# An fp32 transformer layer on one core: another order for the first projection groups and for the last weighted sums, and two operations moved in the rotary stage

## The chip, the cores and the metric

The kernel runs on one core of a Trainium2 chip. The metric is the device time of one execution in microseconds; lower is better. Three runs of the kernel before are shown, and one more execution was taken with the profiler.

## The reference, cut to what matters

The layer has 2 x 1024 tokens of 512 features, 32 heads of 16 and an inner width of 1792.

```python
xq, xk, xv = x @ wq.T, x @ wk.T, x @ wv.T          # 32 heads of 16
xq, xk = rotary_pos_emb(xq), rotary_pos_emb(xk)    # all pairs turn by the same angle, the position
probs = softmax(causal(xq @ xk.T * 16 ** -0.5))
x = layernorm(x + (probs @ xv) @ wo.T)
nx = rmsnorm(x) * ln_w
x = layernorm(x + (silu(nx @ gate_w.T) * (nx @ up_w.T)) @ down_w.T)
```

## The kernel before, in words

Every engine has a program of its own, written out by hand; the engines meet only through counting semaphores. An engine's instructions run in the order of its program, so an instruction that waits holds back all that stand behind it. The exact fp32 products are made of parts: each operand is split into a high part (`*_hi`, type fp32r, a cast on ScalarE) and a low part (`*_lo`, the rest, a subtraction on VectorE or GpSimd), and `product` (L1256) issues three matmuls, hi x hi, lo x hi and hi x lo.

**Rotary stage.** The tokens come in four blocks of 512 (`tb` 0 to 3). For each block TensorE makes four groups `g` (two of queries, two of keys), each of two halves (even and odd elements) in a pair of PSUM banks, `proj_ps[g % 2]`. A half is `project_half` (L1264): four quarters `k` of the contraction times three matmuls, 12 matmuls of 128 x 512. Then come four value tiles, `project_v` (L1281), 12 matmuls each, alternately in banks 4 and 5. The order of blocks 0 and 1 is at L1396; blocks 2 and 3 (L1415) mix in score products. Of the first block, quarter `k` of the weights and of x are loaded in turn on the SP queue (L402 to L404), cast on ScalarE (L788 to L791) and subtracted on VectorE (L943 to L947). The key weights (L792 to L794, L948 to L951), the cosine and sine tables (L407, L408), the value weights (L409; cast at L796, low part at L1010) and x of the next block follow on the same queue.

A group that TensorE has finished is rotated on VectorE: `rotary_terms` (L953) multiplies both PSUM banks by cosine and sine in four instructions (L958 to L961) and gives the banks free (`proj_free`); `rotary_sums` (L965) adds the terms, which lie in SBUF, in two (L968, L969). ScalarE casts the result, `rotated_hi` (L804, L807), GpSimd subtracts the cast from it, `rotated_lo` (L609, L615; one SBUF tile less another), and the SP queue stores the parts (L474). After a value tile ScalarE copies its bank to SBUF, `v_out` (L797, L801), which gives the bank free (`v_free`) for the tile after next. ScalarE's order in blocks 0 and 1 (L809 to L817) is: rotated part 0, the casts of the next block's x (L786), rotated parts 1 and 2, value copy 0, rotated part 3, value copies 1 to 3. VectorE's order (L1004 to L1013) has the low part of the value weights behind group 1 of block 0, and two low parts of the next block's x (L940) behind group 1 and two behind group 2.

**Attention**, 32 steps of two heads, is not touched.

**Feed-forward.** For each block of 512 tokens, 14 steps over the inner width. `gate_up` (L1469) makes the gate and up products of 128 inner features (24 matmuls), ScalarE applies silu (L890) and casts the down weights (L894), and VectorE's `hidden` (L1135) multiplies (L1139), splits the result (L1142, L1144) and makes the low part of the down weights (L1149). `down` (L1483) adds the step's share to the four output tiles `y_ps` (banks 0 to 3), 12 matmuls. TensorE runs `gate_up(i)` and then `down(i - 1)`; the parts have two buffers, taken in turn. In the last block the last `down` (L1530) counts each tile, and VectorE's end (L1233 to L1251) does for each tile of 128 tokens the residual sum (L1246), the statistics (L1084, L1087) and, one tile later, the norm (L1240). GpSimd makes 1/sqrt(variance) for each tile (L773, L774, the second with `pow`), and SP stores each tile (L579 to L582).

Of the kernel before, what the change touches and what calls it, by code (L numbers as in the profile page):

```python
# [24 lines left out]
P = 128  # L25
# [17 lines left out]
PAIRS_BATCH = HEADS // 2  # L43

# [103 lines left out]
def layer_kernel(nc, x, xT, wqT, wkT, wvT, woT, ln_w, gateT, upT, downT, cos, sin, out):  # L148
    ctx = ExitStack()
    with ctx:  # L150
# [22 lines left out]
        norm_sb = fixed("norm_sb", [P, 7, ST])  # L173
        mhalf, var_eps, rstd1, ms_eps, rms, var_eps2, rstd2 = (norm_sb[:, n, :] for n in range(7))
# [101 lines left out]
        d_lo.append(Place(nc, O_AT)("d_lo1", [P, DIM], F32R))  # L276
        DOWN_AT = TOP - IT * DIM * 4
# [6 lines left out]
        proj_ps = [bank[0:2], bank[2:4]]  # L284
# [6 lines left out]
        gate_ps, up_ps = bank[4], bank[5]  # L291

# [85 lines left out]
        out_ready = sem("out_ready")  # L378
        out_stored = [sem(f"out_stored{r}") for r in range(2)]
# [20 lines left out]
        def _(sp):  # L400
# [179 lines left out]
            for s in range(ST):  # L580
                sp.wait_ge(out_ready, ST * n + s + 1)
                sp.dma_start(out_tiles[:, n * ST + s, :], res[n % 2][:, s, :]).then_inc(out_stored[n % 2], 16)  # L582
# [5 lines left out]
        def _(pool):  # L588
# [6 lines left out]
            pool.sem_inc(down_done, 1)  # L595
            nc.gpsimd.memset(mhalf, -0.5)
            nc.gpsimd.memset(ident[:], 0.0).then_inc(setup_done, 1)
            pool.wait_ge(setup_done, 1)
# [171 lines left out]
            for s in range(ST):  # L770
# [4 lines left out]
                    .then_inc(rstd2_done, 1)  # L775


        @block.scalar
        def _(act):
# [29 lines left out]
            for tb in range(NBLK - 2):  # L809
                for g in range(4):  # L810
                    if g == 3:
                        v_out(tb, 0)
                    rotated_hi(tb, g)
                    if g == 0:
                        x_hi_of(tb + 1)
                for s in range(1, ST):
# [70 lines left out]
            def silu_of(n, i, r):  # L887
# [3 lines left out]
                at_least(act, down_done, n * FFN_STEPS + i)  # L891
# [39 lines left out]
            silu_of(NBLK - 1, IT - 1, 1)  # L931
# [3 lines left out]
        def _(dve):  # L935
# [17 lines left out]
            def rotary_terms(tb, g):  # L953
                cos_j, sin_j = (t[:, tb % 2 * BLK:(tb % 2 + 1) * BLK] for t in (cos_sb, sin_sb))
                use = tb * 4 + g
                even, odd = proj_ps[g % 2]
# [47 lines left out]
            for tb in range(NBLK - 2):  # L1004
                for g in range(4):
# [6 lines left out]
                    if 1 <= g < 3:  # L1012
                        x_lo_of(tb + 1, (2 * g - 2, 2 * g - 1))  # L1013
# [121 lines left out]
            def hidden(n, i, r):  # L1135
# [5 lines left out]
                at_least(dve, down_done, done)  # L1141
# [89 lines left out]
            hidden(NBLK - 1, IT - 1, 1)  # L1231

            n = NBLK - 1  # L1233
            dve.wait_ge(rstd2_done, n)
            dve.wait_ge(out_ready, ST * n)

            def last_norm(s):
                dve.wait_ge(rstd2_done, n + s + 1)
                z = res[n % 2][:, s, :]
                nc.vector.tensor_scalar(z, z, mv2[:, s, 0:1], rstd2[:, s:s + 1], ALU.subtract, ALU.mult)\  # L1240
                    .then_inc(out_ready, 1)

            for s in range(ST):
                z = res[n % 2][:, s, :]
                dve.wait_ge(down_done, 1 + ffn_done(n, IT - 1) + s)
# [3 lines left out]
                if s:  # L1249
                    last_norm(s - 1)  # L1250
            last_norm(ST - 1)  # L1251


# [9 lines left out]

# [307 lines left out]
```

## Time and profile before

| | us |
|---|---|
| Median of 3 runs | 1100.83 (1100.5 to 1102.05) |
| The profiled execution | 1102.67 |
| Its span, first to last instruction | 1100.9 |
| TensorE busy | 1077.1 (98%) |
| VectorE busy | 774.6 (70%) |
| ScalarE busy | 512.1 (47%) |
| GpSimd busy | 130.9 (12%) |

Times within the run are microseconds from the start of the span. The engines are called PE (TensorE; PEld is its weight load), DVE (VectorE), ACT (ScalarE), POOL (GpSimd) and SP; a "q" behind a name is its queue. A row of the timeline has the start, the duration, the engine, the line, what is written <- what is read, and in brackets the idle time ahead with what ended it; xN merges N instructions in a row. Matmuls are pipelined: their durations overlap, and the distance of their starts is what each costs.

### The profile page before, as it was taken

To read this page: it belongs to the slowest core of one execution; us is meant where nothing else is said; L and a number is where in the kernel's file an instruction comes from. 1 tells how busy PE (TensorE), PEld (TensorE's weight loads), DVE (VectorE), ACT (ScalarE), POOL (GpSimd) and SP (SyncE) were. 2 spreads that over 40 slices of the span, in tenths; PEclk is the share of its full clock that TensorE was granted. 3 is DMA by queue.
4 is the path that set the end of the run, shared out by engine and by line. 5 is a ranking of instruction groups with operands and counts; after the bars stand their busy time and mean duration, and the time that the engine had idled before them with its cause. 6 is when DMAs were issued, how large, how long until landed. Compare 5 with 4: busy or idle time off the path is not lost.

```text
span 1100.9 us, 22586 instructions
## 1 busy us (share of the span) xinstructions
PE 1077.1 (98%) x8224; PEld 744.9 (68%) x8224; DVE 774.6 (70%) x1867; ACT 512.1 (47%) x917; POOL 130.9 (12%) x231
## 2 busy tenths in 40 slices
PE   6999999999999999999999999999999999999996
PEld 5787665555555555555556888878888788878885
DVE  5667789999999999999944556565564756555444
ACT  4131137777777777777746322323123231322220
POOL 2541330000010002103310001000000001000001
PEclk9999999999999999999999999999999999999998
DMA  6876565666644456445332200102001200001001
GB/s 231 252 260 183 155 201 127 146 151 157 151 87 88 80 119 159 80 104 123 73 124 54 74 1 1 58 1 96 0 1 58 79 17 1 1 1 39 0 0 38
DMA packets 60312, 98.22 MB, mean 89 GB/s; under 512 B 9536, under 2 KB 26432, under 8 KB 60224
## 3 DMA queue, kind: packets, MB, share of 16 engines
q1 hardware_dynamic: 60224, 97.02, 33.1%
q8 instruction: 59, 0.97, 0.4%
q14 instruction: 29, 0.24, 0.1%
HBM read 58.46 MB, written 38.01 MB: 88 GB/s over the span
## 4 chain that ended last, share of the span: by engine, by line
PE 94%; DVE 3%; ACT 1%; issue 1%; DMA 1%; SPq 0%; POOLq 0%; POOL 0%; ACTq 0%; DVEq 0%
PE psum L1259 56%; PE psum L1359 15%; PE psum L1311 11%; PE psum L1325 9%; PE psum L1334 2%; PE psum L1465 1%; ACT probs L833 1%; DMA x_raw<-xT 1%; DVE res L1156 1%; DVE x_lo L940 0%; DVE stats L1084 0%; DVE res L1246 0%; DVE w_lo L1010 0%; DVE rot L969 0%; DVE term L958 0%
## 5 line engine op out<-in xcount | busy, mean ns | idle before, releaser
L833 ACT ACTIVATE probs<-psum 128x512 f32<-128x512 f32 x576 | 312.9, 595 | 98.1 <-PE psum L1334 50.6
L999 DVE CUSTOM_DVE_ANT_0 psum<-psum,later 128x128 f32<-128x128 f32 (+3 forms) x512 | 238.8, 519 | 35.1 <-PE psum L1311 32.4
L1359 PE MATMUL psum<-probs,v_pair 128*32 128x256 f32 (+1 forms) x2816 | 197.3, 350 | 0.5 <-ACT o_sb L845 0.5
L1311 PE MATMUL psum<-k_st,q_st 48*128 48x512 f32 (+3 forms) x768 | 157.4, 426 | 0.0
L995 DVE TENSOR_REDUCE row_max<-psum 128x2 f32<-128x1024 f32 x128 | 152.7, 1213 | 5.5 <-PE psum L1311 4.1
L1139 DVE TENSOR_TENSOR hid<-psum,hid 128x512 f32<-128x512 f32 x56 | 38.7, 691 | 152.0 <-PE psum L1259 151.9
L1325 PE MATMUL psum<-q_st,k_st 50*128 50x512 f32 (+3 forms) x768 | 142.9, 391 | 2.5 <-ACT probs L833 2.2
L1311 PEld LDWEIGHTS psum<-k_st,q_st 48*128 48x128 f32 x768 | 69.7, 184 | 90.9 <-issue 56.8
L890 ACT ACTIVATE hid<-psum 128x512 f32<-128x512 f32 x56 | 33.5, 599 | 207.7 <-PE psum L1259 189.8
L1359 PEld LDWEIGHTS psum<-probs,v_pair 128*32 128x32 f32 x2816 | 66.9, 108 | 51.2 <-issue 18.7
L1325 PEld LDWEIGHTS psum<-q_st,k_st 50*128 50x128 f32 x768 | 72.3, 185 | 34.8 <-ACT probs L833 24.6
L1259 PE MATMUL psum<-nx_hi,u_hi 128*128 128x512 f32 x224 | 87.4, 390 | 1.5 <-DVE hid L1139 1.5
L1259 PE MATMUL psum<-nx_hi,g_hi 128*128 128x512 f32 x224 | 88.0, 393 | 0.0
L1259 PE MATMUL psum<-nx_hi,g_lo 128*128 128x512 f32 x224 | 87.8, 392 | 0.0
L1259 PE MATMUL psum<-nx_lo,g_hi 128*128 128x512 f32 x224 | 87.6, 391 | 0.0
L1259 PE MATMUL psum<-d_hi,h_hi 128*128 128x512 f32 x224 | 87.6, 391 | 0.0
L1259 PE MATMUL psum<-d_lo,h_hi 128*128 128x512 f32 x224 | 87.6, 391 | 0.0
L1259 PE MATMUL psum<-d_hi,h_lo 128*128 128x512 f32 x224 | 87.3, 390 | 0.0
L1259 PE MATMUL psum<-nx_hi,u_lo 128*128 128x512 f32 x224 | 87.2, 389 | 0.0
L1259 PE MATMUL psum<-nx_lo,u_hi 128*128 128x512 f32 x224 | 87.1, 389 | 0.0
L999 DVE DVE_READ_ACCUMULATOR2_ANT row_max<- 128x1 f32 x512 | 72.8, 142 | 0.0
L1334 PE MATMUL psum<-hide_q,pick 64*128 64x64 bf16 (+1 forms) x1024 | 66.8, 209 | 0.0
(119 smaller groups left out, 1573.4 us busy)
## 6 DMA issues: line engine op xcount, KB each, us to landing
qk_parts<-rot_hi SPq DMA_DIRECT2D x32, 512.0 KB, 5.2
q_st<-qk_parts SPq DMA_DIRECT2D x64, 192.0 KB, 5.2
k_st<-qk_parts SPq DMA_DIRECT2D x64, 192.0 KB, 5.8
qk_parts<-rot_lo SPq DMA_DIRECT2D x16, 512.0 KB, 5.9
attn_raw<-o_sb SPq DMA_DIRECT2D x64, 128.0 KB, 2.5
q_st<-m_turn SPq DMA_DIRECT2D x256, 2.0 KB
res<-x SPq DMA_DIRECT2D x4, 1024.0 KB, 6.2
recip<-sum_recip SPq DMA_DIRECT2D x16, 256.0 KB
```

The costliest lines, as they stand in the source:

```text
L833: nc.scalar.activation(probs[:, n, :], st_ps[n % ST_RING], ACT.Exp, scale=SCALE)\
L890: nc.scalar.activation(hid[:], gate_ps, ACT.Silu).then_inc(silu_done, 1)
L995: nc.vector.tensor_reduce(own[:, c, :, qb:qb + 1], src[:, :, 0:w], AX.X, ALU.max)\
L999: ins = nc.vector.tensor_tensor_reduce(src[:, h, 0:w], src[:, h, 0:w], later[:, BLK - w:], 1.0, 2 * MASKED, ALU.add, ALU.max, own[:, c, h, ...
L1139: nc.vector.tensor_tensor(hid[:], up_ps, hid[:], ALU.mult).then_inc(hid_done, 1)
L1156: nc.vector.tensor_tensor(z, y_ps[s], z, ALU.add).then_inc(sum2_done, 1)
L1259: mm = nc.tensor.matmul(to, left[a_], right[b_], start=first and n == 0, stop=last and n == len(PAIRS) - 1)
L1311: mm = nc.tensor.matmul(to[:, h, 0:w], q_st[s][rows, qb * P:(qb + 1) * P], k_st[s][rows, c * BLK:c * BLK + w], start=True, stop=True)
L1325: mm = nc.tensor.matmul(to[h], k_st[s][rows, kb * P:(kb + 1) * P], q_st[s][rows, q0 * P:(q0 + blocks) * P], start=True, stop=not cut)
L1334: mm = nc.tensor.matmul(to[h][:, cols], pick[rows, half, :], hide_q[rows, of], start=False, stop=half == 1)
L1359: mm = nc.tensor.matmul(o_ps[rows:rows + 2 * HD, cols:cols + count * P].rearrange("r (q x) -> r q x", x=P), v_pair[j % 2][:, kb, h, :], we ...
L1465: mm = nc.tensor.transpose(c_ps(n, k)[:, s * P:(s + 1) * P], norm_tok[:, s, k * P:(k + 1) * P], ident[:])
```

## The change

Start. TensorE first multiplies zeros ten times (`warm_up`), on a tile that GpSimd clears first of all. `first_groups` makes groups 0 and 1 of block 0 together, quarter by quarter: in each of the first three quarters the four hi x hi matmuls, then the four lo x hi, then the four hi x lo, with a wait for the low parts ahead of each kind; in the last quarter group 0's six ahead of group 1's six. In blocks 0 and 1 the groups take turns in three pairs of banks instead of two. The loop over these blocks is written out.

Order in blocks 0 and 1. ScalarE copies value tile 1 ahead of rotated part 3. VectorE makes the second two low parts of the next block's x behind group 3 instead of group 2.

End. In the last block, `gate_up` of steps 12 and 13 stand together; the `down` products of steps 11 to 13 follow tile by tile: tiles 0 and 1 with steps 11 and 12, then both with step 13, then tile 2 and tile 3 with all three. Step 13 gets a third buffer of its parts. VectorE no longer norms tiles 0 to 2: GpSimd makes a shift (minus mean times 1/sqrt) for each, and ScalarE applies it as one activation; tile 3 stays on VectorE.

```diff
+LAST_DOWN = 3
+LAST_BUFFERS = (1, 0, 2)
+WARM_UP = 10
...
+        third = Place(nc, fixed.at)
+        for name, parts in (("h_hi2", h_hi), ("h_lo2", h_lo), ("d_hi2", d_hi), ("d_lo2", d_lo)):
+            parts.append(third(name, [P, BLK], F32R))
...
-        proj_ps = [bank[0:2], bank[2:4]]
+        proj_ps = [bank[0:2], bank[2:4], bank[6:8]]
...
+        def proj_pair(tb, g):
+            return proj_ps[(tb * 4 + g) % 3] if tb < NBLK // 2 else proj_ps[g % 2]
...
             for s in range(ST):
-                sp.wait_ge(out_ready, ST * n + s + 1)
+                if s < ST - 1:
+                    sp.wait_ge(out_ready, ST * n + s + 1)
+                else:
+                    sp.wait_ge(last_ready, 1)
...
+            nc.gpsimd.memset(term[0][:], 0.0).then_inc(setup_done, 1)
             nc.gpsimd.memset(mhalf, -0.5)
...
                 nc.gpsimd.tensor_tensor(rstd2[:, tile], var_eps2[:, tile], mhalf[:, tile], ALU.pow)\
                     .then_inc(rstd2_done, 1)
+                if s == ST - 1:
+                    break
+                link(nc.gpsimd.tensor_scalar(last_shift[:, tile], mv2[:, tile, 0], -1.0, None, ALU.mult))
+                pool.wait_ge(rstd2_done, n + s + 1)
+                nc.gpsimd.tensor_tensor(last_shift[:, tile], last_shift[:, tile], rstd2[:, tile], ALU.mult)\
+                    .then_inc(last_shift_done, 1)
+                pool.wait_ge(last_shift_done, s + 1)
...
                     if g == 3:
                         v_out(tb, 0)
+                        v_out(tb, 1)
                     rotated_hi(tb, g)
                     if g == 0:
                         x_hi_of(tb + 1)
-                for s in range(1, ST):
+                for s in range(2, ST):
                     v_out(tb, s)
...
-                at_least(act, down_done, n * FFN_STEPS + i)
+                if r < 2:
+                    at_least(act, down_done, n * FFN_STEPS + i)
...
-            silu_of(NBLK - 1, IT - 1, 1)
+            n = NBLK - 1
+            silu_of(n, IT - 1, LAST_BUFFERS[-1])
+            for s in range(ST - 1):
+                act.wait_ge(last_shift_done, s + 1)
+                z = res[n % 2][:, s, :]
+                nc.scalar.activation(z, z, ACT.Identity, bias=last_shift[:, s:s + 1], scale=rstd2[:, s:s + 1])\
+                    .then_inc(out_ready, 1)
...
-                    if 1 <= g < 3:
-                        x_lo_of(tb + 1, (2 * g - 2, 2 * g - 1))
+                    if g % 2:
+                        x_lo_of(tb + 1, (g - 1, g))
...
-                at_least(dve, down_done, done)
+                if r < 2:
+                    at_least(dve, down_done, done)
...
-            def last_norm(s):
-                dve.wait_ge(rstd2_done, n + s + 1)
-                z = res[n % 2][:, s, :]
-                nc.vector.tensor_scalar(z, z, mv2[:, s, 0:1], rstd2[:, s:s + 1], ALU.subtract, ALU.mult)\
-                    .then_inc(out_ready, 1)
             for s in range(ST):
                 z = res[n % 2][:, s, :]
-                dve.wait_ge(down_done, 1 + ffn_done(n, IT - 1) + s)
+                dve.wait_ge(down_done, 1 + ffn_done(n, IT - LAST_DOWN) + s)
                 nc.vector.tensor_tensor(z, y_ps[s], z, ALU.add).then_inc(sum2_done, 1)
                 dve.wait_ge(sum2_done, n * ST + s + 1)
                 tile_stats(z, stats[:, 1, s, :], mv2[:, s, :], mv2_done)
-                if s:
-                    last_norm(s - 1)
-            last_norm(ST - 1)
+            dve.wait_ge(rstd2_done, n + ST)
+            nc.vector.tensor_scalar(z, z, mv2[:, s, 0:1], rstd2[:, s:s + 1], ALU.subtract, ALU.mult)\
+                .then_inc(last_ready, 1)
...
+            def warm_up():
+                zeros = term[0][:].bitcast(BF16)
+                pe.wait_ge(setup_done, 1)
+                for _ in range(WARM_UP):
+                    nc.tensor.matmul(bank[5], zeros[:, 0:P], zeros[:, 0:BLK], start=True, stop=True)
+            def first_groups():
+                for k in range(KT):
+                    last = k == KT - 1
+                    pe.wait_ge(w_hi_done, k + 1)
+                    pe.wait_ge(x_hi_done, k + 1)
+                    parts = ((w_hi, x_hi), (w_lo, x_hi), (w_hi, x_lo))
+                    jobs = [(n, g, half) for g in range(2) for half in range(2) for n in range(3)]
+                    if not last:
+                        jobs.sort(key=lambda job: job[0])
+                    waited = 0
+                    for n, g, half in jobs:
+                        if n == 1 and waited == 0:
+                            pe.wait_ge(w_lo_done, k + 1)
+                            waited = 1
+                        if n == 2 and waited == 1:
+                            pe.wait_ge(x_lo_done, k + 1)
+                            waited = 2
+                        left, right = parts[n]
+                        cols = slice((g * 2 + half) * P, (g * 2 + half + 1) * P)
+                        mm = nc.tensor.matmul(proj_pair(0, g)[half], left[0][:, k, cols], right[0][:, k, :],
+                                              start=k == 0 and n == 0, stop=last and n == 2)
+                        if last and half == 1 and n == 2:
+                            mm.then_inc(proj_done, 1)
...
                 if half == 0:
-                    pe.wait_ge(proj_free, use + 1)
+                    pe.wait_ge(proj_free, use + (n * 2 + j >= NBLK // 2))
...
-            with pe.Fori(0, NBLK // 2 - 1) as n:
-                for j in range(2):
-                    for g in range(4):
-                        for half in range(2):
-                            project_half(n, j, g, half)
-                    for s in range(ST):
-                        project_v(n, j, s)
+            warm_up()
+            first_groups()
+            for j in range(NBLK // 2):
+                for g in range(0 if j else 2, 4):
+                    for half in range(2):
+                        project_half(0, j, g, half)
+                for s in range(ST):
+                    project_v(0, j, s)
...
+            def down_tile(n, i, s):
+                done = n * FFN_STEPS + i
+                r = LAST_BUFFERS[i - (IT - LAST_DOWN)]
+                pe.wait_ge(h_lo_done, done + 1)
+                pe.wait_ge(d_lo_done, done + 1)
+                rows = slice(s * P, (s + 1) * P)
+                return product(y_ps[s], (h_hi[r][:, rows], h_lo[r][:, rows]), (d_hi[r][:], d_lo[r][:]),
+                               False, i == IT - 1)
+            def last_steps(n):
+                gate_up(n, IT - 2, 0)
+                gate_up(n, IT - 1, 1)
+                steps = range(IT - LAST_DOWN, IT)
+                for s in range(2):
+                    for i in steps[:-1]:
+                        down_tile(n, i, s)
+                for s in range(2):
+                    down_tile(n, IT - 1, s).then_inc(down_done, 1)
+                for s in range(2, ST):
+                    for i in steps:
+                        mm = down_tile(n, i, s)
+                    mm.then_inc(down_done, 1)
...
                 if n + 1 == NBLK:
-                    ffn_steps(n, 2, IT)
+                    ffn_steps(n, 2, IT - 2)
+                    last_steps(n)
                     continue
...
-            down(NBLK - 1, IT - 1, 1, last=True)
```

## Rows read from the trace of the kernel before

**Rows 1.** The chain that ended last, shares of the span by engine, whole run.

```profile
PE 94%; DVE 3%; ACT 1%; issue 1%; DMA 1%; SPq 0%; POOLq 0%; POOL 0%; ACTq 0%; DVEq 0%
```

**Rows 2.** The waits, whole run: us in total, times, longest us.

```profile
PE psum L1259 <- DVE x_lo L940: 8.4, 3, 7.2
```

**Rows 3.** The timeline of TensorE, 0 to 24 us.

```profile
11.64 0.77 PE L1259 MATMUL psum<-x_hi,w_hi 128*128 128x512 f32 x1 [0.33 <-DVE x_lo L940]
...
15.71 0.59 PE L1259 MATMUL psum<-x_hi,w_hi 128*128 128x512 f32 x1
...
16.13 0.40 PE L1259 MATMUL psum<-x_lo,w_hi 128*128 128x512 f32 x1
...
23.20 0.39 PE L1259 MATMUL psum<-x_hi,w_lo 128*128 128x512 f32 x1
```

**Rows 4.** The timeline of the end, 1089 to 1097 us.

```profile
1089.56 0.69 DVE L1246 TENSOR_TENSOR res<-psum,res 128x512 f32<-128x512 f32 x1 [1.22 <-PE psum L1259]
...
1091.11 0.40 PE L1259 MATMUL psum<-d_hi,h_lo 128*128 128x512 f32 x1
1091.12 0.66 DVE L1246 TENSOR_TENSOR res<-psum,res 128x512 f32<-128x512 f32 x1
1091.36 0.23 POOL L773 TENSOR_SCALAR norm_sb<-mv 128x1 f32<-128x1 f32 x1 [99.95 <-DVE mv L1087]
1091.68 0.58 POOL L774 TENSOR_TENSOR norm_sb<-norm_sb 128x1 f32<-128x1 f32 x1
...
1095.04 0.69 DVE L1246 TENSOR_TENSOR res<-psum,res 128x512 f32<-128x512 f32 x1
...
1096.49 0.18 DVE L1087 BATCH_NORM_AGGREGATE mv<-stats 128x2 f32<-128x6 f32 x1
```

**Rows 5.** Groups of GpSimd's instructions: count | busy us, mean ns | idle before.

```profile
L684 POOL MEMSET v_pair<- 128x512 f32 x2 | 1.0, 532 | 0.2 <-POOL rot_lo L615 0.2
...
L749 POOL TENSOR_TENSOR norm_sb<-norm_sb 128x4 f32<-128x4 f32 x4 | 0.8, 200 | 0.3
```

**Rows 6.** The timeline of ScalarE and VectorE, 5 to 21 us.

```profile
5.62 0.62 ACT L791 CAST x_hi<-x_raw 128x512 fp32r<-128x512 f32 x1
...
12.18 0.68 DVE L940 TENSOR_TENSOR x_lo<-x_raw,x_hi 128x512 fp32r<-128x512 f32 x1
...
18.90 1.91 ACT L796 CAST w_hi<-w_raw 128x2048 fp32r<-128x2048 f32 x1 [4.65 <-DMA w_raw<-wvT]
```

**Rows 7.** DMA issues, 0 to 30 us: KB, us from issue (here 7.24) to landing.

```profile
sin_sb<-sin SPq DMA_DIRECT2D x1, 512.0 KB, 8.9
```

**Rows 8.** The timeline of all engines, 18 to 45 us.

```profile
18.26 0.69 DVE L958 TENSOR_TENSOR term<-psum,cos_sb 128x512 f32<-128x512 f32 x1 [2.99 <-PE psum L1259]
...
21.50 0.68 DVE L969 TENSOR_TENSOR rot<-term,term 128x512 f32<-128x512 f32 x1
...
23.43 2.43 POOL L615 TENSOR_TENSOR rot_lo<-rot,rot_hi 128x1024 fp32r<-128x1024 f32 x1 [17.92 <-ACT rot_hi L807]
...
26.95 0.68 DVE L969 TENSOR_TENSOR rot<-term,term 128x512 f32<-128x512 f32 x1
...
27.67 2.29 DVE L1010 TENSOR_TENSOR w_lo<-w_raw,w_hi 128x2048 fp32r<-128x2048 f32 x1
28.81 3.41 POOL L615 TENSOR_TENSOR rot_lo<-rot,rot_hi 128x1024 fp32r<-128x1024 f32 x1 [2.95 <-ACT rot_hi L807]
...
36.53 0.68 DVE L969 TENSOR_TENSOR rot<-term,term 128x512 f32<-128x512 f32 x1
...
38.20 0.58 ACT L801 COPY v_sb<-psum 128x512 f32<-128x512 f32 x1
...
44.09 0.47 PE L1259 MATMUL psum<-w_hi,x_hi 128*128 128x512 f32 x1 [1.46 <-ACT v_sb L801]
```

**Rows 9.** All writes of x_lo: duration in ns, min/median/max.

```profile
L940 DVE TENSOR_TENSOR x_lo<-x_raw,x_hi x16: 681/686/2886, 6.4 to 82.8; 128x512 fp32r<-128x512 f32 x16
```

**Rows 10.** One stretch near the end: us, busy (and count) of PE, PEld, DVE, ACT, POOL; PEclk, DMA share, GB/s.

```profile
1095.00:1096.00 1.00, 0.00 (x0) 0.00 (x0) 0.97 (x3) 0.00 (x0) 0.78 (x2) 0.50 0.01 2
```

More of the change, by code:

```diff
@@ L172, in layer_kernel @@
         mv2 = fixed("mv2", [P, ST, 2])
-        norm_sb = fixed("norm_sb", [P, 7, ST])
-        mhalf, var_eps, rstd1, ms_eps, rms, var_eps2, rstd2 = (norm_sb[:, n, :] for n in range(7))
+        norm_sb = fixed("norm_sb", [P, 8, ST])
+        mhalf, var_eps, rstd1, ms_eps, rms, var_eps2, rstd2, last_shift = (norm_sb[:, n, :] for n in range(8))
         O_AT = fixed.at
@@ L276, in layer_kernel @@
         d_lo.append(Place(nc, O_AT)("d_lo1", [P, DIM], F32R))
+        third = Place(nc, fixed.at)
+        for name, parts in (("h_hi2", h_hi), ("h_lo2", h_lo), ("d_hi2", d_hi), ("d_lo2", d_lo)):
+            parts.append(third(name, [P, BLK], F32R))
+        assert third.at <= fixed.at + KT * BLK * 4
         DOWN_AT = TOP - IT * DIM * 4
@@ L378, in layer_kernel @@
         out_ready = sem("out_ready")
+        last_shift_done = sem("last_shift_done")
+        last_ready = sem("last_ready")
         out_stored = [sem(f"out_stored{r}") for r in range(2)]
@@ L595, in _ @@
             pool.sem_inc(down_done, 1)
+            nc.gpsimd.memset(term[0][:], 0.0).then_inc(setup_done, 1)
             nc.gpsimd.memset(mhalf, -0.5)
             nc.gpsimd.memset(ident[:], 0.0).then_inc(setup_done, 1)
-            pool.wait_ge(setup_done, 1)
+            pool.wait_ge(setup_done, 2)
             nc.gpsimd.affine_select(out=ident[:], in_=ident[:], compare_op=ALU.not_equal, fill=1.0, base=0,
@@ L955, in rotary_terms @@
                 use = tb * 4 + g
-                even, odd = proj_ps[g % 2]
+                even, odd = proj_pair(tb, g)
                 dve.wait_ge(proj_done, use + 1)
@@ L1230, in _ @@
                     ffn_step(n, 12 + r, r)
-            hidden(NBLK - 1, IT - 1, 1)
             n = NBLK - 1
+            hidden(n, IT - 1, LAST_BUFFERS[-1])
             dve.wait_ge(rstd2_done, n)
             dve.wait_ge(out_ready, ST * n)
-            def last_norm(s):
-                dve.wait_ge(rstd2_done, n + s + 1)
-                z = res[n % 2][:, s, :]
-                nc.vector.tensor_scalar(z, z, mv2[:, s, 0:1], rstd2[:, s:s + 1], ALU.subtract, ALU.mult)\
-                    .then_inc(out_ready, 1)
             for s in range(ST):
                 z = res[n % 2][:, s, :]
-                dve.wait_ge(down_done, 1 + ffn_done(n, IT - 1) + s)
+                dve.wait_ge(down_done, 1 + ffn_done(n, IT - LAST_DOWN) + s)
                 nc.vector.tensor_tensor(z, y_ps[s], z, ALU.add).then_inc(sum2_done, 1)
@@ L1275, in project_half @@
                         pe.wait_ge(x_lo_done, n * 8 + j * 4 + k + 1)
-                    mm = product(proj_ps[g % 2][half], (w_hi[w][:, k, cols], w_lo[w][:, k, cols]),
+                    mm = product(proj_pair(n * 2 + j, g)[half], (w_hi[w][:, k, cols], w_lo[w][:, k, cols]),
                                  (x_hi[j][:, k, :], x_lo[j][:, k, :]), k == 0, k == KT - 1)
@@ L1505, in ffn_steps @@
                         ffn_step(n, i * 2 + r, r)
-            pe.wait_ge(setup_done, 2)
+            def down_tile(n, i, s):
[19 more added lines that the diff above has]
+                    mm.then_inc(down_done, 1)
+            pe.wait_ge(setup_done, 3)
             for k in range(KT):
```

## The prediction, made before the change was timed

> **What bounds the kernel now.** I read the chain of waits first. 94% of it is TensorE [rows 1], so a microsecond gains only where TensorE stands idle, runs slowly, or has finished while others still work. The waits then give the idle places: 8.4 us for low parts of x before the first groups, 7.2 of it before the first matmul [rows 2]; the row at 44.09 shows 1.46 us on ScalarE's copy of a value tile [rows 8]. The timeline of TensorE shows the third thing. Two starts still lie 0.42 us apart at 15.71 and 16.13, and from there to 23.20 there are 31 steps of 0.228 [rows 3]: 512 columns at 1.2 GHz, then at 2.4 GHz, though the granted clock is recorded as 1.00. Behind the last matmul (1091.11 + 0.40) come 9.4 us of VectorE, GpSimd and one store [rows 4]. So the change has three places: 0 to 23 us, the value tiles of block 0 (34 to 44 us), and the end.
>
> **Start: TensorE alone.** Ten matmuls on zeros come before the data. They need one memset of 128x512; its like took 0.53 us [rows 5], so they start near 1.9 and, at 0.42 each, end near 6.1. Before, the next work waited for the low part of x; now the products of high parts start once x_hi is there (5.62 + 0.62, so 6.3) [rows 6]. Two groups of two halves now share each quarter: 12 matmuls, 2.74 us at 0.228, where quarters arrive some 2 us apart and the last is complete at 12.86 [rows 6]. Quarters so end at 9.1, 11.8 and 14.5, each after its successor's data, and nothing waits. In the last quarter the first group goes first: done after 42 matmuls, 15.9, its results readable near 16.3; the second at 17.3. Before, both ended with the matmul after 23.20: 6.2 us ahead. This takes the fast clock from the first true product. Slow until 8.7, say, would put the first group at 17.5; the rows can't decide, since no row of before has matmuls without gaps from 2 us. I take fast: the nearest rows are those of the burst from 11.64, nearly without pause, which began slow and went on fast from 16.13 [rows 3], and the new one too begins well ahead of its true products. The Trainium skill, "TensorE: Matmul & The Clock Gate", part 1, says that the gated state is the default and activity releases it; the trace agrees [rows 3], and by it the fast case follows.
>
> **Start: those behind TensorE.** A gain counts only up to the next wait, which I look for in program order. VectorE's first terms need the sine table too, which lands at 7.24 + 8.9 = 16.14 [rows 7], so they start at 16.3 where they did at 18.26. From the first term to the end of the sums are 3.92 us (18.26 to 22.18) [rows 8]: group 0 is rotated by 20.2. ScalarE has its large value weight cast until 18.90 + 1.91 = 20.81 [rows 6], then casts rot_hi (1.05), and GpSimd's rot_lo runs from 21.95 to 24.38 (2.43) [rows 8]. VectorE's next sums would start at 20.2 + 2.63 = 22.85 (the sums take 1.29 of the 3.92), amid it. [Rows 8, 9] show what then happens: rot_lo issued at 28.81 took 3.41 us, ending 2.26 after w_lo, and x_lo beside it waited in turn until 32.2: one x_lo took 2886 ns where the median is 686. Hence the sums of group 1 wait 1.55 us, to 24.4, and end at 25.7. From their end to the end of the sums of group 2 took 37.21 - 27.63 = 9.58, with the collision of rot_lo, w_lo and x_lo within [rows 8]; that gives 35.3. The first value copy stands behind that rotated part on ScalarE: it started 0.99 after and took 0.58 [rows 8]. So bank 4 is free at 36.9 and TensorE's third value tile starts at 37.0.
>
> The Trainium skill, "SBUF — State Buffer", on the shared port pair, says that a VectorE instruction with two SBUF inputs and a GpSimd instruction that reads SBUF exclude each other for the whole instruction, the first to start winning; the trace agrees in both directions [rows 8, 9]. Without the rule the start would gain 1.55 us more.
>
> TensorE gets there after 120 matmuls at 0.228 from 6.3, at 33.7, so **a new idle of 3.3 us** opens where the old one (1.5, for the second copy) closes. The second copy, now ahead of the fourth rotated part, ends at 37.5 and keeps nobody: its tile is asked for at 39.8. Before, that fourth tile started at 44.09 [rows 8]. **The start gains 44.09 - 39.8 = 4.3 us**; without the block 5.9; without any wait 7.7 (36.4).
>
> What costs nothing, and why. The third pair of banks lets group 2 start at 17.3, while group 0's terms are read until 18.8; with two pairs 1.5 us would be lost, under the later wait. The low parts moved behind the last rotation end near 41.5 (group 3's sums are blocked once more, by 0.9); their product comes at 42.6 + 1.4, so 2.5 us of cover. On the SP queue the loads of x tiles keep their place; they wait for block 0's last rot_lo, which comes only some 2 us sooner, so 2.3 us of their slack go; TensorE waited for low parts of x three times in the whole run, all at the start [rows 2]. GpSimd's memset is done long before its next work at 21.95. TensorE's written-out loop ran once anyway. From 44 us on the chain is TensorE's, so the shift stays.
>
> **End.** The matmuls are the same in number. Steps 11 and 12 of tiles 2 and 3 move behind step 13's wait, but 12 of tiles 0 and 1 still cover it, as 12 did before, so TensorE ends where it did. Behind its wait for step 13 it has 24 matmuls instead of 12; counted back from 1091.11 [rows 4] they begin at 1085.7. Tile 0 is readable at 1086.8, tile 1 0.7 later, tile 2 at 1089.5, tile 3 at 1091.6. VectorE takes 1.56 us per tile without a norm (1089.56 to 1091.12) [rows 4]: tiles at 86.8, 88.4, 89.9, 91.6. The last thus comes when TensorE does, not at 1095.04: 3.4 us. Its three norms of 0.5 us go to ScalarE, idle there. GpSimd gets two small operations more per tile (0.2 for 128x4 [rows 5], plus 0.1 of waiting each): with 0.9 for its old two (1091.36 to 1092.26) [rows 4], 1.5 per tile, under VectorE's 1.56, so it is just free for tile 3. From the last aggregate (96.67) to the end were 4.2 us [rows 4]; they remain. **The end gains 3.4 us.** If each new one cost as much as the pow beside it (0.57), GpSimd would need 2.2 per tile and end 1.8 late: gain 1.6. If contention went too, 3.6.
>
> **Sum:** 4.3 + 3.4 = 7.7. The profiled execution took 1102.67 (span 1100.9, 1.8 around it); it would take 1095.0. The median of the runs is 1.84 below that execution, so **1093.1**. A measurement of this kernel tells about 0.2% (2.2 us) from no change.
>
> **Rivals.**
> No block (0.17): the sums slip in before rot_lo, or share with it. For it: half a microsecond of order decides elsewhere. Against: 2886 ns [rows 9]. Time 1100.83 - 5.9 - 3.4 = 1091.5, and 1089.7 if copies never wait.
> The clock falls in the new idle (0.15). At the end the granted clock was 0.50 in 1095:1096, with no matmul since 1091.51 [rows 10]; the 1.5 us idle at 44 left it high. Price by the first burst, 4.5 us at half rate, so 2.2: 1095.3. The Trainium skill, "TensorE: Matmul & The Clock Gate", part 1, says that idleness brings the slow state back; the trace agrees at its end [rows 10].
> GpSimd bounds the end (0.10): 1094.9.
> Given back (0.05): a later wait of fixed time (a load landing, a phase of the score steps) takes the shift; only the end's 3.4 are left, or nothing: 1097.4 to 1100.8. Against: 94% of the chain is TensorE [rows 1].
> Slower (0.03): the clock falls there and stays low. Each matmul costs 0.2 more; the 7.7 are gone after 39 of them, and through block 1's eight halves (24 + 96) it is 24 us: 1117. Against: after the 7.2 us of the first wait it was slow for only 9 us.
> My forecast has 0.50. A warm-up that does nothing costs 0.7 within it (group 0 at 17.5 moves rot_lo and the sums by that; the rest is under the wait).
>
> **Numbers.** Low end: 1100.83 - 5.9 - 3.6 = 1091.3, widened to 1090.9 for part of the case without waits. High end: a fallen clock and half of GpSimd's delay, 1096.3. Faster 0.92, same 0.05, slower 0.03.
>
> **What would show it.** Matmuls 0.23 apart by 6.5 us; first terms at 16.3; sums of group 1 not before 24.3 though the terms ended at 22.7; TensorE idle 3.3 us before the third value tile, released by ScalarE's copy; fourth tile near 39.8; last sum 0.1 us behind the last matmul and the end 6 us behind it. No idle before the third tile, or 0.42 steps behind it, would make it wrong.

## The result, and the profile after

The changed kernel takes 1097.23 us (median of 7 runs, 1096.80 to 1097.88), the kernel before in the same comparison 1101.07 (7 runs, 1100.50 to 1102.26): ratio 0.9964, 95% interval 0.9952 to 0.9976. It is faster by 3.8 us, where 7.7 were forecast. The time is above the predicted range's end (1096.3). The profiled execution of it took 1097.44 us, with a span of 1095.1 against 1100.9.

| us | before | after | gained |
|---|---|---|---|
| first terms of VectorE | 18.26 | 16.66 | 1.6 |
| value tile that waited for ScalarE's copy | 44.09 (fourth) | 36.65 (third) | |
| fourth value tile, first matmul | 44.09 | 41.07 | 3.0 |
| last matmul ahead of the scores | 90.21 | 87.09 | 3.1 |
| first score product | 90.52 | 88.52 | 2.0 |
| last matmul | 1091.11 | 1088.41 | 2.7 |
| end of the span | 1100.9 | 1095.1 | 5.8 |
| time outside the span | 1.77 | 2.34 | -0.6 |

**The start.** TensorE's timeline after, 6 to 42 us:

```profile
6.75 1.17 PE L1321 MATMUL psum<-x_hi,w_hi 128*128 128x512 f32 x4 [0.52 <-ACT x_hi L819]
7.75 1.08 PE L1321 MATMUL psum<-x_hi,w_lo 128*128 128x512 f32 x4
...
33.84 0.39 PE L1289 MATMUL psum<-w_hi,x_lo 128*128 128x512 f32 x1
36.65 0.47 PE L1289 MATMUL psum<-w_hi,x_hi 128*128 128x512 f32 x1 [2.42 <-ACT v_sb L829]
36.96 0.39 PE L1289 MATMUL psum<-w_lo,x_hi 128*128 128x512 f32 x1
37.19 0.51 PE L1289 MATMUL psum<-w_hi,x_lo 128*128 128x512 f32 x1
37.50 0.63 PE L1289 MATMUL psum<-w_hi,x_hi 128*128 128x512 f32 x1
37.93 0.63 PE L1289 MATMUL psum<-w_lo,x_hi 128*128 128x512 f32 x1
...
40.49 0.51 PE L1289 MATMUL psum<-w_lo,x_hi 128*128 128x512 f32 x1
40.84 0.40 PE L1289 MATMUL psum<-w_hi,x_lo 128*128 128x512 f32 x1
41.07 0.39 PE L1289 MATMUL psum<-w_hi,x_hi 128*128 128x512 f32 x1
```

Read the first column. Four matmuls take 1.00 and 0.92 us at 6.75 and 7.75: the fast clock, from the first true product. Behind the idle of 2.42 us the first steps are fast too, but from 37.50 to 40.49 the starts lie 0.43 apart, seven times, which is 1.2 GHz. The stretch of these steps in the view by windows (busy time and count of PE, PEld, DVE, ACT, POOL; then granted clock, DMA share, GB/s):

```profile
36.00:42.00 6.00, 5.35 (x17) 4.27 (x18) 4.77 (x7) 2.63 (x5) 3.60 (x2) 0.72 0.39 101
```

The granted clock is 0.72 there. The twelve matmuls of the third tile took 41.07 - 36.65 = 4.42 us, where 12 x 0.228 make 2.74: **1.7 us lost to the clock** (1.6 against the same tile in e4 below, which took 2.84).

What led up to the idle, in the timeline of the other engines after:

```profile
21.82 2.40 POOL L635 TENSOR_TENSOR rot_lo<-rot,rot_hi 128x1024 fp32r<-128x1024 f32 x1 [15.86 <-ACT rot_hi L835]
...
23.26 1.52 DVE L1004 TENSOR_TENSOR rot<-term,term 128x512 f32<-128x512 f32 x1 [0.15 <-DVE term L997]
24.70 0.68 DVE L1005 TENSOR_TENSOR rot<-term,term 128x512 f32<-128x512 f32 x1
...
27.62 3.48 DVE L976 TENSOR_TENSOR x_lo<-x_raw,x_hi 128x512 fp32r<-128x512 f32 x2
...
34.98 1.04 ACT L835 CAST rot_hi<-rot 128x1024 fp32r<-128x1024 f32 x1 [8.52 <-DVE rot L1005]
35.93 1.07 ACT L829 COPY v_sb<-psum 128x512 f32<-128x512 f32 x2
```

This answers to [rows 8]. The first sum of group 1 takes 1.52 us instead of 0.69: it was issued at 23.26, GpSimd's low part ran to 24.22, and its work came behind that. The Trainium skill, "SBUF — State Buffer", on the shared port pair, describes such a block: of a VectorE instruction with two SBUF inputs and a GpSimd instruction that reads SBUF, the later one waits for the other's end. The duration of 1.52 agrees with it. The copy of value tile 0 stands behind rotated part 2, and frees the bank 0.6 us after 35.93.

**The middle.** TensorE at the first score product, after:

```profile
87.09 0.39 PE L1289 MATMUL psum<-x_hi,w_lo 128*128 128x512 f32 x1
88.52 0.44 PE L1373 MATMUL psum<-k_st,q_st 48*128 48x384 f32 x2 [1.05 <-DMA k_st<-qk_parts]
```

Before, this product followed 0.31 us behind the last matmul of the prologue; now it follows 1.43 behind and waits 1.05 for a load of k. The SP queue and ScalarE, after, say why that load comes no sooner:

```profile
71.19 0.59 ACT L829 COPY v_sb<-psum 128x512 f32<-128x512 f32 x1 [2.13 <-PE psum L1289]
71.68 1.05 ACT L835 CAST rot_hi<-rot 128x1024 fp32r<-128x1024 f32 x1
...
78.70 0.97 SPq L444 DMA_DIRECT2D q_st<-qk_parts  x1
...
81.33 0.45 SPq L444 DMA_DIRECT2D k_st<-qk_parts  x1
...
84.36 0.42 SPq L444 DMA_DIRECT2D k_st<-qk_parts  x1
```

The eight loads of attention steps 0 and 1 are issued from 78.70 to 84.36 (81.17 to 85.34 before), step 0's last at 81.33. They read what the stores of block 1's rotated parts wrote. Its last rotated part is cast at 71.68, behind the copy of value tile 1, which the change put ahead of it and which waited 2.13 us for TensorE; VectorE's sums had ended at 69.75.

The order is not all of it. Step 0's last load of k reads in the timelines of before and after:

```profile
83.48 0.42 SPq L428 DMA_DIRECT2D k_st<-qk_parts  x1
```

```profile
81.33 0.45 SPq L444 DMA_DIRECT2D k_st<-qk_parts  x1
```

The view of this load alone gives 6.0 us to landing before and 7.1 after. So it landed near 89.5 before, 1.0 us ahead of the product at 90.52, and near 88.4 after. It was issued 2.15 us sooner and landed only 1.05 sooner.

**The end**, all engines, after (compare [rows 4]):

```profile
1087.45 0.82 ACT L966 ACTIVATE res<-res,norm_sb 128x512 f32<-128x512 f32 x1 [8.72 <-POOL norm_sb L801]
...
1088.41 0.39 PE L1289 MATMUL psum<-d_hi,h_lo 128*128 128x512 f32 x1
...
1088.84 0.69 DVE L1276 TENSOR_TENSOR res<-psum,res 128x512 f32<-128x512 f32 x1
...
1089.07 0.22 POOL L793 TENSOR_SCALAR norm_sb<-mv 128x1 f32<-128x1 f32 x1
...
1090.29 0.18 DVE L1123 BATCH_NORM_AGGREGATE mv<-stats 128x2 f32<-128x6 f32 x1
...
1090.63 0.22 POOL L793 TENSOR_SCALAR norm_sb<-mv 128x1 f32<-128x1 f32 x1
...
1091.55 0.55 DVE L1280 TENSOR_SCALAR res<-res,mv,norm_sb 128x512 f32<-128x512 f32 x1 [1.07 <-POOL norm_sb L794]
```

The last sum starts 0.04 us behind the last matmul's end. GpSimd's period per tile is 1090.63 - 1089.07 = 1.56, just VectorE's own. From the last matmul's start to the span's end are 6.7 us (9.8 before): 3.1 gained.

### The profile page after: what moved, and what is told of

It reads as the page before. It is cut to its first block, busy times and chain, and to the rows that moved or that the text cites. A ratio compares the mean times of both kernels' runs of the same rounds, so it can differ in the third digit from the quotient of the medians.

```text
span 1095.1 us, 22618 instructions
## 1 busy us (share of the span) xinstructions
PE 1078.5 (98%) x8234; PEld 745.5 (68%) x8234; DVE 774.5 (71%) x1864; ACT 514.3 (47%) x920; POOL 132.0 (12%) x238
## 4 chain that ended last, share of the span: by engine, by line
PE 92%; DVE 3%; DMA 2%; ACT 1%; issue 1%; POOL 1%; SPq 0%; POOLq 0%; ACTq 0%; DVEq 0%
PE psum L1289 53%; PE psum L1421 16%; PE psum L1373 11%; PE psum L1387 9%; PE psum L1396 2%; PE psum L1321 1%; DMA qk_parts<-rot_hi 1%; PE psum L1528 1%; DMA k_st<-qk_parts 1%; ACT probs L862 1%; DVE res L1193 1%; DMA x_raw<-xT 0%; DVE x_lo L976 0%; DVE rot L1005 0%; DVE term L994 0%
```

## The experiments

In the expectations, L says that the loads land at a fixed time and swallow whatever TensorE gains ahead of them, P that all gained ahead of the scores passes through, C that the fallen clock costs its own 1.6 to 2 us. S, F, R, A and W are told where they are used. All times are medians; "before" is the kernel before, run beside them on the same chip. e1 to e4, e5 to e8 and e9 to e12 ran on three different chips, so kernels of different comparisons are compared best by their ratios to before (the changed kernel: 0.9964).

**e1: first value copy ahead of rotated part 2.** In block 0 only:

```
-                    if g == 3:
+                    if g == 3 and tb:
+                        v_out(tb, 0)
+                    if g == 2 and tb == 0:
                         v_out(tb, 0)
+                    if g == 3:
                         v_out(tb, 1)
```

> The changed kernel with one move more: in block 0 ScalarE copies value tile 0 ahead of rotated part 2 instead of behind it. The copy is then done near 31.7, before TensorE asks at 34, so the idle of 2.4 us and the slow matmuls behind it (8 steps of 0.43 instead of 0.23) should both be gone, and value tile 3 of block 0 should start 4 us sooner. Theory L (the first score product waits for its load from DRAM, whose time is set by the stores and loads ahead of it, not by TensorE): the wait at 88.5, now 1.05 us, grows by about the 4 us, and the total stays within 0.5 us of the changed kernel's 1097.2. Rival P (the chain is TensorE's from there on, as the prediction said): the total falls by 4 us to 1093.2.

**e2: the x tiles of block 3 loaded earlier**, right behind block 2's (`load_x(3)` behind `load_x(2)`, its place in block 1 taken out).

> The changed kernel with the load of block 3's x issued right behind block 2's, near 47 us, where the DMA engines stand idle soon after, instead of at 65.5 between the stores of groups 1 and 2 of block 1. Theory L: this takes 1 MB (2.6 us at 400 GB/s) out of the full stretch ahead of the first score loads, the wait at 88.5 goes, and TensorE's first score product comes 1 us sooner: total 1096.1. Rival P: no more than that wait of 1.05 us can be there to gain either, but if the load's time is set by something else (the rotation of group 3, the SP queue) nothing changes: 1097.2.

**e3: both.**

> Both moves of the two runs beside it. Theory L: alone the first brings nothing and the second 1 us; together they bring more than their sum, about 1 plus what the earlier loads leave room for (2.6 us less the 1.1 of the first alone), so 2.5 us, total 1094.7. Rival P: the sum of the two runs, 4 to 5 us.

**e4: nine spare products in the idle.** They go to a free bank, so only the idle is filled:

```
+                    if j == 0 and s == 2:
+                        pe.wait_ge(proj_free, 4)
+                        for _ in range(9):
+                            nc.tensor.matmul(bank[2], w_hi[0][:, 0, 0:P], x_hi[0][:, 0, :], ...)
                     project_v(0, j, s)
```

> The changed kernel with 9 spare matmuls of 128x512 (into a bank that nobody uses then) on TensorE between value tiles 1 and 2 of block 0, so that it works through most of its idle. Theory C (the idle lets the clock fall; the steps of 0.43 from 37.5 to 40.5 cost 1.6 us): the matmuls after the wait are 0.23 apart all through and value tile 3 starts 1.5 us sooner, with no change to who waits for whom. By theory L the total stays at 1097.2, since the wait for the load grows by as much. Rival: the slow steps come from elsewhere (contention with ScalarE's copies or the port), then they stay.

Measured, against before at 1101.69: e1 1095.22 (ratio 0.9945, 0.9931 to 0.9958), e2 1097.83 (0.9961, 0.9947 to 0.9974), e3 1094.89 (0.9942, 0.9928 to 0.9955), e4 1094.98 (0.9945, 0.9931 to 0.9958). TensorE in e4:

```profile
34.31 2.20 PE L1468 MATMUL psum<-x_hi,w_hi 128*128 128x512 f32 x9
36.92 0.47 PE L1289 MATMUL psum<-w_hi,x_hi 128*128 128x512 f32 x1 [0.41 <-ACT v_sb L829]
37.23 0.39 PE L1289 MATMUL psum<-w_lo,x_hi 128*128 128x512 f32 x1
37.45 0.40 PE L1289 MATMUL psum<-w_hi,x_lo 128*128 128x512 f32 x1
...
86.09 0.44 PE L1373 MATMUL psum<-k_st,q_st 48*128 48x384 f32 x2
```

The third tile starts no sooner (36.92), yet no step behind it is slow, and its stretch by windows has a granted clock of 1.00:

```profile
36.00:42.00 6.00, 5.59 (x25) 4.32 (x24) 5.06 (x7) 2.80 (x5) 3.31 (x2) 1.00 0.39 100
```

So the slow steps hang on the idle, and C holds. The other profiles bear it out: e1, e3, e6 and e8 have no such idle and no slow stretch. By the profile, e4's last matmul ahead of the scores comes 1.3 us sooner than in the changed kernel (85.77), and its score product 2.4 us sooner, as it needed no wait (0.32 behind the last matmul). L falls: the loads start sooner too (from 76.92), since ScalarE's copies in block 1, which wait for TensorE, come sooner. Step 0's last load is issued only 0.45 us sooner than in the changed kernel (80.88) and takes 5.2 us instead of 7.1; nothing in the edit explains this second part. P does not hold either: in e1, TensorE stands idle again, at the loads:

```profile
85.34 0.44 PE L1376 MATMUL psum<-k_st,q_st 48*128 48x384 f32 x2 [2.14 <-DMA k_st<-qk_parts]
```

TensorE was 4.3 us ahead of the changed kernel there and kept 3.2 of it; e1's median lies between what L and P gave. e2's edit changes nothing that the medians show, with or without e1's. In the profiles, e2's wait for the loads is 1.25 us (1.05 without the edit) and e3's 1.40 (2.14 without it), so a small effect of the x tiles is left open.

**e5: step 1's loads behind the stores of the next block's first group.** S: the two steps' loads share the DMA engines. F: a load takes a fixed time.

```
                     load(0, 0)
-                    load(1, 1)
...
+                    if tb == NBLK - 2 and g == 0:
+                        load(1, 1)
```

> The kernel after, with step 1's eight-way split of the k and q loads ahead of block 2 issued behind the stores of group 0 of block 2 instead of ahead of them, so that step 0's four loads have the DMA engines to themselves. Theory S (the two steps' loads share the DMA engines, and step 0's last part lands at 88.5 us only because step 1's parts move beside it): the last k part of step 0 lands by 87.5, the first score product starts as soon as TensorE is done, 0.3 us behind the last matmul of the prologue (about 87.4), the idle of 1.05 us put down to the k load is gone, and the whole gains 1.1 us: 1096.1. Theory F (a load has a fixed time from issue to landing, whatever moves beside it): the score product stays at 88.5 and the time at 1097.2. Against both: step 1's loads now come too late for step 1 and open a wait at about 90 us of 1 to 3 us, 1098 to 1100.

**e6: e1 and e5 together.**

> The first of the earlier edits (first value tile's copy ahead of rotated part 2 in block 0 as well, which removed the idle of TensorE at 33.7 us and its slow steps) with step 1's loads issued late. Theory S: that kernel's wait of 2.14 us for the k load goes, and the score product starts at about 83.1 instead of 85.3: 2.2 us less than it, about 1093.0 against 1095.2. Theory F: no gain over it, 1095.2. If ScalarE's and GpSimd's own work (rotated part 3, its low part) is what makes step 0's last part ready late, the loads are issued no sooner and only part goes: 1094 to 1095.

**e7: second value copy early in block 0 alone.** R: in block 1 the moved copy delays the last rotated part and the loads.

```
                     if g == 3:
                         v_out(tb, 0)
-                        v_out(tb, 1)
+                        if tb == 0:
+                            v_out(tb, 1)
                     rotated_hi(tb, g)
...
-                for s in range(2, ST):
+                for s in range(1 if tb else 2, ST):
```

> The kernel after, with the second value tile's copy put ahead of the last rotated part in block 0 alone; block 1 keeps the old order (rotated part 3 first). Theory R (in block 1 the moved copy holds ScalarE for the value product until 71.2 us, so that rotated part 3 starts at 71.7 instead of about 69.8, its low part, the stores and all eight loads follow it): rotated part 3 starts by 70.2, the loads are issued 1 to 1.9 us sooner, the score product starts at 87.4 without a wait, 1096.1. Rival: TensorE then waits for the second value tile's copy in block 1, and gives 0.5 to 1 us back: 1096.8 to 1097.2 with the last matmul of the prologue later than 87.1. If the loads' time is set by the stores and not by rotated part 3, nothing changes: 1097.2.

**e8: e1, e5 and e7 together.**

> All three together: first value copy ahead of rotated part 2 in block 0, second value copy early in block 0 alone, step 1's loads late. Theories S and R both: TensorE runs through from 16 us to the first score product at about 82.8 to 83.1, 1092.7 to 1093.0, faster than the kernel before and the changed one. If S falls and R holds: about 1094. If both fall: 1095.2.

Measured, against before at 1101.43: e5 1097.13 (0.9962, 0.9950 to 0.9975), e6 1093.85 (0.9937, 0.9924 to 0.9950), e7 1096.61 (0.9957, 0.9944 to 0.9970), e8 1093.76 (0.9935, 0.9922 to 0.9947).

In e7 ScalarE's rotated part and TensorE's first score product read:

```profile
70.27 1.06 ACT L835 CAST rot_hi<-rot 128x1024 fp32r<-128x1024 f32 x1 [1.38 <-DMA qk_parts<-rot_lo]
...
87.24 0.44 PE L1374 MATMUL psum<-k_st,q_st 48*128 48x384 f32 x2
```

The cast is 1.4 us sooner and the loads are issued from 77.72 (78.70), as R says. The product is 1.3 us sooner, without a wait, and the span 1094.0 (1095.1); of the median 0.6 shows, within its interval. In e5 the wait is gone as well (product at 87.68, 0.32 behind the last matmul), but its median moved by only 0.1 and its span by 0.3; its own start was 0.4 later.

That the wait is gone does not by itself show R or S. e2, e9, e11 and e12 below have the changed kernel's order on ScalarE and of the loads in block 1, and their waits are 1.25, 0.55, 0.53 us and none. In e12 step 0's last load was issued at 81.64, later than in the changed kernel, and landed after 5.5 us, not 7.1. So the changed kernel's 1.05 is from the upper end of what this order gives. What R has shown is the earlier issue, by 1.0 us.

In e6 the edit of e5 reads:

```profile
84.30 0.44 PE L1377 MATMUL psum<-k_st,q_st 48*128 48x384 f32 x2 [0.83 <-DMA k_st<-qk_parts]
```

Against e1's wait of 2.14, 0.83 is left, where S had 0 and F had 2.14. From the first issue to the last landing of step 0's loads are 7.9 to 8.2 us in the three kernels without step 1's beside them (e5, e6, e8), and 8.3 to 10.4 in the eleven with eight loads. So S may hold in part, from almost nothing to some 2 us; its share can't be told from the scatter. Most of the time, 7.9 us, remains when step 1's loads are away. e7's edit on top (e8) gives nothing measurable; TensorE then waited 0.77 us for the second value copy in block 1.

**e9 and e10: the parts of the change alone**, on the kernel before. e9 has the warm-up, the first groups by quarters, the third pair of banks, the moved value copy and low parts; e10 has the last down block by tiles with its norms.

> The kernel before with the hunks of the start alone (warm-up, quarters of two groups, moved value copy, moved low parts; the last down block and its norms as before). If start and end add up, the start alone shows what is left of its 4.3 us after slow steps (1.6) and the k load: first score product at 88.5 against 90.5, 2.0 us to the span, 1099.1 to 1099.5. Theory A (additive): 1101.4 - 2.0 = 1099.4, and the end from the last matmul stays at 9.4 us. Rival: the start gives back later than the first score product what it had won, and the time is 1101 or more.

> The kernel before with the hunks of the end alone (last down block tile by tile, norms on ScalarE, shift on GpSimd). Theory A: 3.1 us from the last matmul (6.3 us behind it instead of 9.4), the last matmul where it was: 1101.4 - 3.1 = 1098.3. Rival: the last matmul comes later, as step 13's hidden part or the held-back down products make TensorE wait, and less than 2.5 us are left: 1099 or more; the time outside the span rises by 0.3 us in either case if it is the stores' end that does it.

**e11: the changed kernel without its warm-up.**

```
-            warm_up()
             first_groups()
```

> The kernel after without its ten warm-up products. Theory W (the early matmuls start the fast clock): the first true matmuls lie 0.43 apart for about 9 us from 6.2, so group 0's products are done at about 17.5 instead of 15.9 and the first terms start at 17.9 to 18.0 instead of 16.66; rotated part 2 and value copy 0 follow 0.8 to 1.3 later, so the idle ahead of the third value tile shrinks to 1 us or less, since TensorE itself comes 2 to 2.5 us later; the slow steps at 37.5 may go with it. The first score product then hangs on the loads: 88.5 to 89.8, 1097.2 to 1098.5. Rival: the warm-up does nothing, steps of 0.23 from the first true matmul, 1097.2.

**e12: the low parts of x in their old places.**

```
-                    if g % 2:
-                        x_lo_of(tb + 1, (g - 1, g))
+                    if 1 <= g < 3:
+                        x_lo_of(tb + 1, (2 * g - 2, 2 * g - 1))
```

> The kernel after with the low parts of x (tiles of the next block) back in their old places, behind the terms of groups 1 and 2. Theory: VectorE's x_lo then stand ahead of the sums of group 2 and collide with GpSimd's w_lo as before, so rotated part 2 and value copy 0 come 2 to 4 us later in block 0, the idle of TensorE ahead of its third value tile grows from 2.4 to 4.5 to 6.5 us, and the slow steps behind it stay; in block 1 the chain to the loads is delayed too: first score product 90 to 91.5, 1098.7 to 1100. Rival: their place doesn't matter, as ScalarE's rotated part 2 waits for something else: 1097.2.

Measured, against before at 1101.99: e9 1099.86 (0.9980, 0.9971 to 0.9989; 11 runs), e10 1099.24 (0.9976, 0.9967 to 0.9985; 11 runs), e11 1098.27 (0.9968, 0.9956 to 0.9980), e12 1096.84 (0.9959, 0.9945 to 0.9973).

The start alone gains 2.1 us, the end alone 2.75. Together 4.9; the ratios multiply to 0.9956, within the interval of the change's own. So A, that the parts add up, is not contradicted. e10's last matmul and last norm:

```profile
1090.45 0.39 PE L1283 MATMUL psum<-d_hi,h_lo 128*128 128x512 f32 x1
...
1093.59 0.55 DVE L1274 TENSOR_SCALAR res<-res,mv,norm_sb 128x512 f32<-128x512 f32 x1 [1.07 <-POOL norm_sb L789]
```

From the last matmul to the span's end (1097.2) are 6.75 us: 3.0 gained. But outside the span e10's runs have 1.84 to 2.50 us (median 2.30), e9's 1.76 to 1.87 as before's 1.73 to 1.83. The changed kernel has 2.01 to 3.13 (median 2.18), the others with the end's part medians of 1.93 to 2.48. So that part gives 0.1 to 0.7 us back outside the span. Which of its operations does it was not tried.

Without the warm-up (e11), TensorE's first true products, and those behind its idle, and the windows' row:

```profile
6.62 2.04 PE L1321 MATMUL psum<-x_hi,w_hi 128*128 128x512 f32 x4 [6.62 <-ACT x_hi L819]
8.46 1.91 PE L1321 MATMUL psum<-x_hi,w_lo 128*128 128x512 f32 x4
...
38.33 0.47 PE L1289 MATMUL psum<-w_hi,x_hi 128*128 128x512 f32 x1 [2.45 <-ACT v_sb L829]
```

```profile
36.00:42.00 6.00, 3.67 (x16) 3.11 (x17) 5.78 (x10) 2.67 (x4) 2.40 (x1) 1.00 0.40 138
```

Four products take 1.84 us at 6.62 instead of 1.00: W, that the early products bring the fast clock, holds. The first terms come at 18.31, 1.65 late (17.9 to 18.0 was expected). I expected the idle to shrink; it stayed at 2.45, since VectorE's chain and TensorE were late by the same. And here, behind the same idle, no step was slow: the idle brings the slow clock often, not always. So the 1.65 us were made up by 42 us, the last matmul ahead of the scores came at 87.15 (87.09 with the warm-up), and both profiles have a span of 1095.1. The median is 1.0 us longer, but the ratios to before differ by only 0.0004 (0.4 us), well inside the intervals: what the warm-up is worth to the whole is not shown. Nor does the one profile speak for all executions of e11: its mean granted clock is 0.999, as in one other, and 0.997 in the remaining four, whose spans are 1096.2 to 1097.3 against 1094.9 and 1095.1.

e12's expectation fell but for the slow steps, which stayed: idle 2.51, score product at 87.71 without a wait, the time that of the changed kernel. What I had overlooked: in either order the first pair of low parts stands ahead of group 2 and waits for GpSimd's low part of group 1 (3.48 us for the two, at 27.6 to 28.0); only the second pair moves, and nothing waits for it. This part of the change brings nothing that these runs show.

## Why the prediction missed, step by step

- **Warm-up and first groups: right.** Steps of 0.23 from 6.75 (forecast 6.5), first terms at 16.66 (16.3); e11 shows that the warm-up brings these steps and the earlier terms.
- **The block of group 1's sums: right in kind, 0.8 us instead of 1.55**, as the terms themselves ended later. Sums of group 2 ended at 34.94 (35.3).
- **The new idle: right.** 2.4 us instead of 3.3 (2.6 as the forecast counts it, from 34.07, where the 120 matmuls end), the third tile at 36.65 (37.0), released by ScalarE's copy.
- **Failed: the third value tile at full clock behind that idle ("fourth tile near 39.8").** The forecast's sum has no term for a slow clock there; it had it as a rival at 0.15 and 2.2 us. It came, at 1.7 us (granted clock 0.72, e4 takes it away). The fourth tile would have started at 39.4 (36.65 + 2.74) and started at 41.07. The only row for the small chance was an idle of half the length, 1.5 us, behind which the clock stayed high. The Trainium skill, "TensorE: Matmul & The Clock Gate", part 1, has idleness bring the half clock back; the changed kernel's trace agrees with its 2.42 us, e11's, with 2.45, does not.
- **Failed: "From 44 us on the chain is TensorE's, so the shift stays".** A share of 94% averages over the run and says nothing of one place where the loads were only just in time. Step 0's last load landed 1.0 us ahead of the first score product before, and 1.05 us sooner after: 3.1 us were gained ahead of this product, 2.0 behind it. The lost 1.1 us has two parts that these runs can't tell apart in size. One is the moved copy. The forecast had it keep nobody, and looked at block 0 alone; it runs in block 1 too, where it held ScalarE until 71.7 and the loads back by 1.0 us (e7). The other is scatter of the loads themselves, 7.1 us underway in the changed kernel and 5.5 in e12, where nothing was lost. The forecast had this rival as "given back", at 0.05, and gave it all or nothing.
- **The end: 3.1 us in the span against 3.4**, with GpSimd's 1.56 per tile (1.5) and the last sum behind the last matmul as forecast; 0.6 us of it goes back outside the span in the profile (0.1 to 0.7 by the medians), a term that the forecast took as fixed.
- **The sum, profile against profile:** 7.7 forecast. The start's net is 1.2 short at the last matmul ahead of the scores (3.1 of 4.3: 1.7 for the clock, less what the earlier third tile gave), the load's wait takes 1.1, the end 0.3, outside the span 0.6. That leaves 4.5; the profiles differ by 5.2. The other 0.7 lies between the first score product and the last matmul, code that the change doesn't touch: 1000.6 us in the profile of before, 999.9 after, and 999.9 to 1000.5 in those of the twelve experiments, so it is most likely scatter.
- **From the profile to the median:** the forecast took 1.84 off. The changed kernel's profile stood only 0.2 above its median. Of 3.8 us measured, against 2.0 + 3.1 - 0.5 = 4.6 from the parts, 0.8 stays open; it is about the size by which the medians of before differ from one comparison to the next (1101.07 to 1101.99).

The two rivals that came true were laid out as alternatives, the first inside the range (1095.3), the second outside it (1097.4 to 1100.8), and they came together, the second in part. By their measured sizes they alone don't leave the range: 1093.1 + 1.2 + 1.1 is 1095.4. With the end's 0.3 and the 0.5 outside the span it is 1096.2, just within the range; the 1.0 us from there to 1097.23 belongs to no step that these runs show.

The best version is e6, or e8, which can't be told from it: 1093.85 and 1093.76 us, 7.6 us under before. By the ratios e6 is 3.0 us under the change. That it comes to what the forecast gave the change is chance: it takes away the slow clock, but also the idle itself, which the forecast had accepted, and it still waits 0.83 us for the loads.

## What to carry to other kernels

An idle of TensorE that an edit opens or lets grow can cost more than its length: price the steps behind it at the slow clock, or give it something to do. A gain early in the run reaches the end only through each later meeting with a transfer; look up, at every such place, by how little the transfer was ahead before, and what on the other engines sets its issue. An operation moved in a loop moves in every pass of it: follow it through the pass in which its input is late, not just the one for which it was moved. A wait at a transfer in one profile is one draw of many: see how it varies in kernels with the same order before giving it a cause.

## What the runs showed of the hardware that was not expected

- An idle of TensorE of 2.4 to 2.6 us brought a stretch at the slow clock in six of the seven profiles that have one: in the changed kernel, e2, e5, e7, e9 and e12 the granted clock of 36 to 42 us was 0.72 each time; in e11, behind 2.45 us that began 1.65 us later, it was 1.00. The place of the fall varies against the restart. In the changed kernel three steps of 0.23 to 0.31 came first, and steps of 0.43 from 37.50, 0.85 us after the restart; in e7, which restarted at 36.67, the first step already took 0.57, and the granted clock of 36 to 37 us was 0.63, so there it fell within the idle.
- The granted clock is recorded as 1.00 at 6 to 10 us of e11 and of the kernel before, where the steps are 0.43 apart or more. At the start of these runs the distance of the steps tells the clock, the record does not.
- The same load of 192 KB, issued at nearly the same time in the same order, took 7.1 us to landing in the changed kernel and 5.5 in e12; over all profiles, step 0's last load took 5.0 to 7.4.
